# First causal step by halves of queries, fills on ScalarE, and four items moved in the local steps of an attention block

## The chip, the cores and the metric

The kernel runs on one core of a Trainium2 chip. The metric is the device time of one execution in microseconds (us); the median of several runs counts. The engines are TensorE (PE in the profile, PEld its weight loads), VectorE (DVE), ScalarE (ACT), GpSimd (POOL) and SyncE (SP, here only a queue for DMAs). Each runs its own instruction stream in order and waits for others through semaphores.

## The reference, cut to what matters

The input x is [2, 1024, 128] in f32. Four stages follow each other, each with a residual and a layernorm in front:

```python
x = x + causal_attention(_layernorm(x), W, b)            # 16 heads of 8, 1024 x 1024 causal, scale 1/sqrt(8)
x = x + quantised_linear(_layernorm(x), wq, ws, bias)    # int8 rows, 128 x 128
x = x + local_attention(_layernorm(x), ...)              # rmsnorm, 16 heads of 64, windows of 128 keys + 32 top-k keys
x = x + quantised_linear(_layernorm(x), wq, ws, bias)
```

The causal attention is softmax(q k^T / sqrt(8) + mask) v for 2 batches and 16 heads. The change touches its first step (batch 0, heads 0 to 3) and the order of some items in the local attention.

## The kernel before

**Causal part.** The 32 pairs of batch and head are worked in 8 steps (`STEPS_A`) of four heads. A step has three parts. *Maxima* (`maximum`, 22 units, L1586 on): TensorE computes scores with queries on partitions and adds the causal mask; VectorE reduces them to the negated row maximum (L953). Units 0 to 5 belong to query tiles 0 to 3 (the first half of queries), units 6 to 21 to tiles 4 to 7, one head each. The results go through a ring of two double banks of PSUM (`turn_free`): a unit waits until the unit two before it is drained. *Rows*: VectorE splits the maxima into three bf16 parts (`split_maxima`), TensorE turns them, VectorE copies them (`copy_rows`), and three DMAs write them as rows 72 to 74 of the query stack `qst`, against rows of ones in the key stack `kst`. *Scores* (`score`, 38 units, L1631): keys on partitions, the stack of 75 rows, so that the product already has the maximum subtracted; ScalarE takes the exponential (L1391), GpSimd clears what lies above the diagonal (L743), and `weigh` (12 groups, L1652) multiplies with the values into bank 7. Units 0 to 10 and groups 0 to 3 belong to the first half of queries, the rest to the second. Score units rotate over banks 4, 5 and 6.

**Order.** Each engine's order comes from sorting nominal times (`pe_order`, `dve_order`, `act_order`, `pool_order`): `max_time`, `score_time`, `weigh_time` for the causal part, `FIRST_AT` for the projections of batch 1 among the maxima of step 0, `B_PE`, `B_ACT`, `B_DVE`, `B_POOL` for a local step (16 steps, one for each window of 128 queries of each batch) and `F_SECOND` for the stage of the second batch between local steps. The times matter only for the order, and each engine executes it in that order. In step 0 all scores come after all maxima and rows; step 1's first maxima stand between.

**Start.** VectorE makes the layernorm of batch 0 in two halves, with a square root on ScalarE for each (L1266). TensorE makes q and k of the first four heads in three copies (L1565), which VectorE and ScalarE split into bf16 parts, and SyncE loads them into the stacks of step 0 (L655, L657). The full projections of batch 0 and, among the maxima of step 0, of batch 1 (L1542, L1545) follow. ScalarE has a fixed stream for this (from L1342 on) and takes its first exponential only behind it. `keep_busy` (L1526) issues matmuls whose result nobody reads: one of 512 columns ahead of each of the 22 maxima of step 0, six ahead of the rows' turn, six ahead of the first score. SyncE issues the loads for step 1, waits for the rows of step 0, and then issues the loads for step 2.

**A local step.** `pg` and `p0` to `p3` turn the probabilities (L1799), with banks 4 and 5 used in turn, so `p1` needs ScalarE's copy of `pg` (L1447). `s0` to `s2` are the scores of the next step (L1784), `g` and `w0` to `w3` the products with values, `q`, `k`, `v` the projections of the step after the next, `out` the output projection.

## Time and profile before

| what | us |
|---|---|
| three runs, median (lowest to highest) | 618.91 (616.62 to 619.54) |
| the profiled execution | 614.38 |
| its span | 612.4 |
| mean granted TensorE clock, share of full | 0.973 |

| engine | busy us | share of the span |
|---|---|---|
| TensorE | 561.5 | 92% |
| VectorE | 442.9 | 72% |
| ScalarE | 406.0 | 66% |
| GpSimd | 240.6 | 39% |

The start takes some 20 us, the causal steps run until about 290 us, the local steps from there to 600. The granted clock is a share of TensorE's full rate of 2.4 GHz: 0.50 means 1.2 GHz. Engines overlap, so a busy share alone names no bound; the idle time ahead of an instruction and what ended it does.

### The profile page before, as it was taken

What the parts mean: (1) busy time and instruction counts of PE and PEld (TensorE: products, weight loads), DVE (VectorE), ACT (ScalarE), POOL (GpSimd) and SP (SyncE); (2) the same over time, 40 slices, a digit from 0 to 9 for tenths busy, and PEclk for the clock granted to TensorE, in tenths of its full rate; (3) what the DMA queues carried; (4) which work ended last, traced back from release to release, by engine and by line L of the source; (5) the groups of instructions that cost most, each with busy time, mean ns of one, the idle gap of its engine ahead of it and who ended that gap; (6) DMA issues with size and microseconds to landing.
All of it is one profiled execution on the core that took longest, in us unless ns stands there. A gap on an engine that the chain in (4) does not pass through costs nothing.

```text
span 612.4 us, 13347 instructions
## 1 busy us (share of the span) xinstructions
PE 561.5 (92%) x4840; PEld 349.3 (57%) x4840; DVE 442.9 (72%) x1263; ACT 406.0 (66%) x902; POOL 240.6 (39%) x470
## 2 busy tenths in 40 slices
PE   6898999999999898999988999999999999999973
PEld 2453434444444343423556777687778778777753
DVE  5777678788789988868477768469936667567565
ACT  4862567676667675798465677766567777677762
POOL 2253525132232443515021856874234353352422
PEclk8898699999999999999998999999999999999988
DMA  3340504154504140000000000000000000000000
GB/s 106 90 60 23 66 3 65 17 88 138 71 20 61 26 56 3 2 1 2 2 2 1 2 2 2 1 2 2 2 1 2 2 19 2 2 19 2 1 19 17
DMA packets 14565, 15.27 MB, mean 25 GB/s; under 512 B 2878, under 2 KB 10049, under 8 KB 14501
## 3 DMA queue, kind: packets, MB, share of 16 engines
q1 hardware_dynamic: 13951, 14.17, 12.4%
q8 instruction: 38, 0.62, 0.4%
q10 hardware_dynamic: 550, 0.26, 0.2%
q14 instruction: 26, 0.21, 0.1%
HBM read 3.67 MB, written 1.05 MB: 8 GB/s over the span
## 4 chain that ended last, share of the span: by engine, by line
PE 64%; DVE 18%; ACT 10%; issue 4%; POOL 3%; DMA 1%; POOLq 0%; DVEq 0%; ACTq 0%
PE PS L1652 9%; PE PS L1608 8%; PE PS L1631 7%; PE PS L1762 6%; DVE neg L953 5%; PE PS L1784 5%; PE PS L1799 4%; PE PS L1831 4%; PE PS L1758 4%; PE PS L1840 3%; PE PS L1822 2%; ACT pr L1471 2%; PE PS L1611 2%; ACT probs L1391 2%; DVE sums L1177 1%
## 5 line engine op out<-in xcount | busy, mean ns | idle before, releaser
L1391 ACT ACTIVATE probs<-PS 128x512 f32<-128x512 f32 (+1 forms) x304 | 156.7, 579 | 86.8 <-PE PS L1631 86.2
L953 DVE TENSOR_REDUCE neg<-PS 128x1 f32<-128x640 f32 (+7 forms) x176 | 174.1, 1025 | 39.0 <-PE PS L1611 38.1
L743 POOL TENSOR_SCALAR_AFFINE_SELECT probs<-probs 128x128 f32<-128x128 f32 (+2 forms) x176 | 60.2, 347 | 146.2 <-ACT probs L1391 141.1
L1471 ACT ACTIVATE pr<-pr,nmin 128x160 f32<-128x160 f32 x256 | 88.0, 419 | 25.7 <-DVE nmin L1165 25.7
L1608 PE MATMUL PS<-kst,qst 72*128 72x512 bf16 (+3 forms) x384 | 99.0, 336 | 6.5 <-DVE neg L953 4.8
L1631 PE MATMUL PS<-qst,kst 75*128 75x512 bf16 (+3 forms) x384 | 97.4, 334 | 3.0 <-ACT probs L1391 2.6
L1165 DVE CUSTOM_DVE_ANT_0 pr<-PS,masks 128x160 f32<-128x160 f32 x256 | 65.0, 319 | 24.9 <-PE PS L1784 24.6
L1652 PE MATMUL PS<-probs,va 128*9 128x512 f32 (+3 forms) x768 | 75.0, 492 | 2.9 <-ACT oT L1405 2.8
L1177 DVE TENSOR_REDUCE sums<-pr 128x6 f32<-128x960 f32 (+1 forms) x48 | 49.9, 1040 | 36.9 <-ACT pr L1471 36.1
L1608 PEld LDWEIGHTS PS<-kst,qst 72*128 72x128 bf16 x384 | 34.1, 100 | 52.3 <-DVE neg L953 25.1
L861 POOL TENSOR_TENSOR pr<-pr,inv 128x768 f32<-128x768 f32 (+1 forms) x42 | 56.5, 1344 | 0.0
L1631 PEld LDWEIGHTS PS<-qst,kst 75*128 75x128 bf16 x384 | 32.6, 100 | 39.2 <-ACT probs L1391 25.4
L860 POOL TENSOR_TENSOR prg<-pr,inv 128x192 f32<-128x192 f32 (+1 forms) x42 | 20.3, 482 | 87.3 <-DVE inv L1179 87.1
L1611 PE MATMUL PS<-causal,identb 128*128 128x128 bf16 x256 | 53.6, 224 | 0.0
L1784 PE MATMUL PS<-kT,qT 64*128 64x160 f32 x512 | 45.0, 317 | 0.7 <-DVE vg L1136 0.7
L1450 ACT ACTIVATE pT<-PS 128x512 f32<-128x512 f32 x64 | 36.1, 594 | 12.6 <-PE PS L1799 12.6
L1799 PE MATMUL PS<-ident,pr 128*128 128x128 f32 x256 | 38.0, 285 | 3.7 <-ACT pgT L1447 3.0
L1784 PEld LDWEIGHTS PS<-kT,qT 64*128 64x128 f32 x512 | 37.3, 193 | 6.5 <-issue 5.6
L1831 PE MATMUL PS<-pT,vw 128*64 128x128 f32 x512 | 38.2, 282 | 0.2 <-ACT pT L1450 0.2
L1762 PE MATMUL PS<-hT,wq 128*128 128x128 f32 x256 | 36.9, 287 | 0.3 <-ACT probs L1391 0.3
L1840 PEld LDWEIGHTS PS<-wo,boT 128*128 128x128 f32 x256 | 30.8, 192 | 10.1 <-issue 6.6
L1611 PEld LDWEIGHTS PS<-causal,identb 128*128 128x128 bf16 x256 | 25.4, 99 | 18.8 <-issue 2.4
(212 smaller groups left out, 849.9 us busy)
## 6 DMA issues: line engine op xcount, KB each, us to landing
qst<-parts SPq DMA_DIRECT2D x63, 64.0 KB
kst<-parts SPq DMA_DIRECT2D x63, 64.0 KB
out_dram<-xs SPq DMA_DIRECT2D x3, 256.0 KB, 2.2
qst<-partsr SPq DMA_DIRECT2D x6, 96.0 KB
kst<-partsr SPq DMA_DIRECT2D x6, 96.0 KB
xs<-in_L_attn_a_x_dram SPq DMA_DIRECT2D x2, 256.0 KB, 3.5
xs<-in_L_attn_a_x_dram SPq DMA_DIRECT2D x1, 512.0 KB, 6.1
wk<-in_L_attn_b_w_k_dram SPq DMA_DIRECT2D x1, 512.0 KB, 5.2
```

Source lines behind the costliest of these rows:

```text
L953: dve.tensor_reduce(neg[:, q % 2, h0:h0 + nh, t], src, X, ALU.max, negate=True).then_inc(max_drained, 1)
L1165: ins = dve.tensor_tensor_reduce(pr[par][:, h0 + h], PS[:, slot + h % 2, KEYS * (h // 2):KEYS * (h // 2 + 1)], masks[at[0]][:, at[1]], 1.0 ...
L1391: act.activation(probs[:, at % PROB_SLOTS, 0:nh * wide], PS[:, SCORE_BANK[q, u], 0:nh * wide], ACT.Exp).then_inc(exped, 1)
L1471: ins = act.activation(pr[par][:, h], pr[par][:, h], ACT.Exp, bias=nmin[:, par, h:h + 1], scale=-1.0)
L1608: mm = pe.matmul(PS[:, bank, at:at + ws], qst[i][0:ROWS, h, P * t:P * (t + 1)], kst[i][0:ROWS, h, s0:s0 + ws], start=True, stop=not last_p ...
L1611: mm = pe.matmul(PS[:, bank, at + ws - P:at + ws], identb[:], causal[:], start=False, stop=True)
L1631: mm = pe.matmul(PS[:, bank, n * wide:(n + 1) * wide], kst[i][0:MROWS, h0 + n, P * j:P * (j + 1)], qst[i][0:MROWS, h0 + n, lo_:lo_ + wide] ...
L1652: mm = pe.matmul(PS[32 * h:32 * h + VCOLS, 7, lo_ - BANK * c:BANK], va[:, q // GROUPS, q % GROUPS, j, h], probs[:, s, (h % per) * wide:(h ...
L1762: mm = pe.matmul(bank[:, P * r:P * (r + 1)], (wq if name[0] == "q" else wk)[:, c:c + P], h, start=True, stop=True)
L1784: mm = pe.matmul(PS[:, slot + half, KEYS * k:KEYS * (k + 1)], qT[rows, par, h0 // 2 + k], kT[rows, par, h0 // 2 + k], start=True, stop=True)
L1799: mm = pe.transpose(bank[:, P * r:P * (r + 1)], src, ident[:])
L1831: mm = pe.matmul(out_of(s, g, r), vw[:, s % 2, 4 * g + r], pT[:, 4 * g + r], start=False, stop=True, skip_group_check=True)
```

## The change

In step 0 the rows are made for each half of queries by itself:

- The maxima of a half are split by VectorE (`split_maxima(0, half)`), and TensorE turns each head's and each query tile's three parts alone (16 turns of 128 x 3 for each half) straight onto partitions 96 to 98 of PSUM. ScalarE copies them onto the same partitions of `qst[0]`. Step 0 needs no copy by VectorE and no DMA of rows, and its scores contract over 99 rows. Rows 64 to 95 of the stacks must hold zeros for this: ScalarE fills both stacks of step 0 with two activations right behind its first one, and SyncE waits for them before it loads the ones (one load more).
- Score units 0 to 10 and their exponentials move among the last maxima of step 0, with masks on GpSimd; weigh groups 0 to 2 stand ahead of step 1's first maximum, group 3 after its fifth.
- The fillers ahead of maxima 6 to 21 of step 0, ahead of the rows' turn and ahead of the first score are left out.
- The turn of the FFN weight moves behind the projections of batch 1; ScalarE loads the table of the exponential behind the first rows.
- Batch 1's last split on GpSimd moves into the ordered list, its statistics on VectorE into the waits of the split of batch 0.
- Local steps: `s0` of the next step goes ahead of `p1` (with ScalarE's copy of `p1` and VectorE's part of `s0`), and for batch 1 the turns of h (`ht0`, `ht1`), the scorer (`sc0`) and the broadcast of the picks (`sp`, `pk`, `oh`) come later.

```diff
+FIRST_ROW = 96
+FIRST_HALF = [t for t, *_ in MAX_UNITS].index(TILES // 2)
+FIRST_SCORES = [PROB_GROUPS[g][0] for g, *_ in PROB_UNITS].index(1)
 def score_time(q, u):
+    if q == 0 and u < FIRST_SCORES:
+        return MAX_START + 16.0 + 0.5 * u
 def weigh_time(q, g):
+    if q == 0 and g < HALF:
+        return STEP_START - 4.5 + 1.5 * g
...
-            "ht0": (3, 9.1), "hc0": (3, 9.65), "ht1": (3, 12.7), "hc1": (3, 13.2), "sc0": (3, 14.5), "sv0": (3, 15.4), ...
+            "ht0": (3, 11.6), "hc0": (3, 12.0), "ht1": (3, 13.5), "hc1": (3, 14.1), "sc0": (3, 15.2), "sv0": (3, 16.1), ...
-            "sp": (6, 3.5), "pk": (6, 3.9), "oh": (6, 4.2), ...
+            "sp": (6, 5.0), "pk": (6, 5.3), "oh": (6, 5.5), ...
-B_PE = [("pg", 0.0), ("p0", 0.45), ("p1", 0.95), ("s0", 1.5), ("s1", 2.5), ...
+B_PE = [("pg", 0.0), ("p0", 0.45), ("s0", 0.95), ("p1", 1.6), ("s1", 2.5), ...
-B_ACT = [("pg", 0.5), ("p0", 1.0), ("p1", 1.6), ("e0a", 3.3), ...
+B_ACT = [("pg", 0.5), ("p0", 1.0), ("p1", 2.2), ("e0a", 3.0), ...
-B_DVE = [("s0", 2.2), ...
+B_DVE = [("s0", 1.7), ...
-FIRST_AT = [("v", (0, 0), 2.0), ("v", (0, 1), 3.5), ("wq", 0, 5.0), ("hT", (1, 0), 5.6), ("hT", (1, 1), 6.6), ("q", (1, 0), 8.0),
-            ("q", (1, 1), 9.5), ("k", (1, 0), 11.0), ("k", (1, 1), 12.5), ("v", (1, 0), 14.0), ("v", (1, 1), 15.5)]
+FIRST_AT = [("v", (0, 0), 2.0), ("v", (0, 1), 3.5), ("hT", (1, 0), 5.0), ("hT", (1, 1), 6.0), ("q", (1, 0), 8.0),
+            ("q", (1, 1), 9.3), ("k", (1, 0), 10.6), ("k", (1, 1), 11.9), ("v", (1, 0), 13.2), ("v", (1, 1), 14.5), ("wq", 0, 15.3)]
...
+    items += [(max_time(0, FIRST_HALF + 2) - 0.05, "a", "half", (0, 0)), (max_time(0, NM), "a", "half", (0, 1))]
...
+            sp.wait_ge(first_filled, 2)
             for i in range(STACKS):
                 sp.dma_start(kst[i][ROWS:MROWS], over(onesb[:, None], [PARTS, QUAD, SEQ])).then_inc(k_ones_in, 16)
+            sp.dma_start(kst[0][FIRST_ROW:FIRST_ROW + PARTS], over(onesb[:, None], [PARTS, QUAD, SEQ])).then_inc(k_ones_in, 16)
             load(1)
-            load_rows(0)
             load(2)
...
-            pool.wait_ge(neg_chain, 4)
-            first_low(1)
...
             act.activation(trial[:], ident[0:1, 0:1], ACT.Sqrt)
+            for stack in (qst[0], kst[0]):
+                act.activation(stack[64:FIRST_ROW].rearrange("p h s -> p (h s)").bitcast(F32).rearrange("p (a b) -> p a b", b=P),
+                               over(ident[64:FIRST_ROW, None], [FIRST_ROW - 64, QUAD * SEQ // 2 // P, P]), ACT.Copy, scale=0.0).then_inc(first_filled, 1)
...
+            def take_first_rows(half):
+                r = RING["half", (0, half)]
+                act.wait_ge(first_turned_rows, half + 1)
+                for two in range(2):
+                    act.activation(qst[0][FIRST_ROW:FIRST_ROW + PARTS, 2 * two:2 * two + 2, BANK * half:BANK * (half + 1)],
+                                   PS[FIRST_ROW:FIRST_ROW + PARTS, 2 * (r % 2) + two, :].bitcast(BF16).rearrange("p (h s) -> p h s", h=2),
+                                   ACT.Copy).then_inc(first_rows, 1)
...
             for i in range(BATCH):
                 if i == 1:
+                    for k in range(2):
+                        first_turned(1, k)
+                    take_first_rows(0)
                     act.wait_ge(w64_in, 16)
                     act.activation(wbf[:], w64[:, :, 0], ACT.Copy).then_inc(w_cast, 1)
-                    act.activation(wqT[:], ready(act, ("wq",))[:, 0:P // 2].bitcast(BF16), ACT.Copy).then_inc(taken_by(("wq",)), 1)
-                    for k in range(2):
-                        first_turned(1, k)
+                    act.activation(trial[:], ident[0:1, 0:1], ACT.Exp)
...
+            def first_rows_of(half):
+                r = RING["half", (0, half)]
+                turn_free(r)
+                pe.wait_ge(neg_chain, 4 * half + 4)
+                for h in range(QUAD):
+                    for t in range(HALF):
+                        mm = pe.transpose(PS[FIRST_ROW:FIRST_ROW + PARTS, 2 * (r % 2) + h // 2, 0:BANK].bitcast(BF16)[:, BANK * (h % 2) + P * t:BANK * (h % 2) + P * (t + 1)],
+                                          nfirst[:, half, :, h, t], identb[:])
+                mm.then_inc(first_turned_rows, 1)
...
                 if k == NM:
-                    if q == 0:
-                        pe.wait_ge(bank_taken[7], PROJECT_USES[7])
-                        keep_busy(6)
-                if q == 0:
+                if q == 0 and k < FIRST_HALF:
                     keep_busy(1, 2 * s)
...
+                rows = MROWS if q > 0 else FIRST_ROW + PARTS
-                if (q, u) == (0, 0):
-                    keep_busy(6).then_inc(kept_busy, 1)
+                if q == 0 and u in (0, FIRST_SCORES):
+                    pe.wait_ge(first_rows, 2 if u == 0 else 4)
```

## Rows read from the trace of the kernel before

**Rows 1.** The page, first part: busy us, share of the span, instructions of each engine.
```profile
PE 561.5 (92%) x4840; PEld 349.3 (57%) x4840; DVE 442.9 (72%) x1263; ACT 406.0 (66%) x902; POOL 240.6 (39%) x470
```

**Rows 2.** Windows: stretch, length, each engine's busy us (instructions), clock, DMA share, GB/s.
```profile
80.00:110.00 30.00, 29.16 (x238) 12.99 (x235) 24.09 (x30) 20.40 (x41) 12.23 (x27) 1.00 0.27 41
410.00:430.00 20.00, 19.75 (x201) 16.23 (x197) 17.77 (x56) 15.27 (x37) 8.84 (x9) 1.00 0.01 2
```

**Rows 3.** Timeline of ScalarE: start, duration, line, operation [idle before <- releaser].
```profile
4.41 0.42 ACT L1255 ACTIVATE brows_t<-brows 3x128 f32<-3x128 f32 x1 [0.52 <-DMA brows<-in_L_attn_a_b_dram]
5.62 0.20 ACT L1266 ACTIVATE root_t<-root_t 128x4 f32<-128x4 f32 x1 [0.28 <-DVE root_t L895]
...
23.29 0.21 ACT L1266 ACTIVATE root_t<-root_t 128x8 f32<-128x8 f32 x1 [0.77 <-DVE root_t L936]
...
48.84 1.28 ACT L1391 ACT_TABLE_LOAD   x1
```

**Rows 4.** Groups of ScalarE by form: line, tiles, shapes, count | busy us, mean ns.
```profile
L1408 ACT ACTIVATE xqT<-PS 128x1024 bf16<-128x1024 bf16 x2 | 2.0, 1020 | 0.8 <-PE PS L1674 0.8
L1408 ACT ACTIVATE xqT<-PS 128x512 bf16<-128x512 bf16 x3 | 1.8, 597 | 4.2 <-PE PS L1674 4.2
```

**Rows 5.** Timeline of VectorE, 21 to 58 us.
```profile
21.04 0.86 DVE L934 BATCH_NORM_STATS2 raw<-xs 128x6 f32<-128x128 f32 x4
...
24.29 2.67 DVE L953 TENSOR_REDUCE neg<-PS 128x4 f32<-128x512 f32 x3
...
37.36 1.69 DVE L953 TENSOR_REDUCE neg<-PS 128x1 f32<-128x640 f32 x2 [0.64 <-PE PS L1611]
...
47.72 4.61 DVE L953 TENSOR_REDUCE neg<-PS 128x1 f32<-128x1024 f32 x4 [0.22 <-PE PS L1611]
...
53.02 0.19 DVE L965 TENSOR_TENSOR nparts<-nrest,nparts 128x32 bf16<-128x32 f32 x1
...
54.03 3.65 DVE L953 TENSOR_REDUCE neg<-PS 128x4 f32<-128x512 f32 x4 [0.25 <-PE PS L1611]
```

**Rows 6.** Timeline of TensorE, 32 to 73 us.
```profile
32.94 0.23 PE L1855 MATMUL PS<-identb,wbf 128*128 128x128 bf16 x1 [1.34 <-ACT wbf L1361]
...
42.04 1.07 PE L1542 MATMUL PS<-ahT,wT 128*128 128x512 f32 x2
...
51.26 1.47 PE L1526 MATMUL PS<-causal,identb 128*128 128x512 bf16 x6 [0.25 <-DVE neg L953]
...
60.22 0.57 PE L1631 MATMUL PS<-qst,kst 75*128 75x512 bf16 x1
...
68.86 1.06 PE L1631 MATMUL PS<-qst,kst 75*128 75x512 bf16 x2
...
71.03 1.90 PE L1652 MATMUL PS<-probs,va 128*9 128x512 f32 x8
```

**Rows 7.** Timeline of TensorE in step 1: weigh group 0, and groups 1 to 3.
```profile
101.68 1.04 PE L1652 MATMUL PS<-probs,va 128*9 128x512 f32 x8
...
104.94 1.48 PE L1652 MATMUL PS<-probs,va 128*9 128x384 f32 x24
```

**Rows 8.** Windows at either level of the granted clock (third from the end).
```profile
26.70:29.60 2.90, 2.90 (x13) 1.38 (x12) 1.22 (x2) 2.90 (x7) 1.28 (x2) 0.50 0.09 15
30.00:57.00 27.00, 23.10 (x142) 12.72 (x141) 21.83 (x27) 13.56 (x34) 13.30 (x13) 1.00 0.26 38
64.00:74.70 10.70, 10.70 (x44) 4.70 (x45) 5.99 (x7) 5.48 (x12) 7.00 (x14) 0.52 0.58 72
```

**Rows 9.** TensorE's waits, 300 to 612 us: us in total, times, longest.
```profile
PE PS L1799 <- ACT pgT L1447: 3.0, 12, 0.3
PE PS L1701 <- POOL hn L796: 1.1, 1, 1.1
PE PS L1799 <- POOL pr L861: 0.9, 1, 0.9
PE PS L1712 <- DVE indexf L1116: 0.4, 1, 0.4
```

More of the change, by code:

```diff
@@ L303 @@
         COUNT[_name, _at] = len(COUNT)
+        RING[_name, _at] = len(RING_KEYS)
+        RING_KEYS.append((_name, _at))
+    elif _name == "half":
         RING[_name, _at] = len(RING_KEYS)
@@ L708, in first_rest, with first_low @@
                                            ALU.subtract).then_inc(rest_made[i][side], 1)
-            def first_low(i):
-                for side in range(2):
+            def first_low(i, sides=range(2)):
+                for side in sides:
                     for k in range(2):
@@ L921, in _, with second_stats @@
                 first_rows(k)
+            def second_stats(ts):
+                chain(*[dve.bn_stats(raw[:, t], xs[:, 1, t]) for t in ts])
             dve.wait_ge(x_in[2], 16)
-            chain(*[dve.bn_stats(raw[:, t], xs[:, 1, t]) for t in range(HALF)])
+            second_stats(range(2))
             dve.wait_ge(bcolr_copied, 2)
@@ L1481, in _ @@
             for what, name, at in ACT_ORDER:
-                if what == "a":
+                if name == "half":
+                    take_first_rows(1)
+                elif what == "a":
                     (exponential if name == "exp" else copy_out)(*at)
@@ L1509, in turn_free @@
                         taken(pe, before)
+                    elif before[0] == "half":
+                        pe.wait_ge(first_rows, 2 * before[1][1] + 2)
                     else:
```

94 lines of the change are left out of this document (58 added, 36 removed), and 4 rows, old and new, of the table F_SECOND.

## Prediction

> **What bounds the kernel now.** I read the tenths on the page first, then TensorE's share by stretch, then the first 75 us engine by engine, then the waits of the local steps. TensorE is busy for 92% of the span [rows 1], 29.2 of 30 us in the causal steps and 19.75 of 20 in the local ones [rows 2]. So TensorE's instruction stream is the path almost everywhere, and a change pays if it takes work or a wait out of that stream. The exception is the start, up to about 69 us. From 24.3 us VectorE's maxima of step 0 set the pace, until the last group (4.61 us from 47.72) ends at 52.33. Then the maxima are split (the last part ends at 53.21), turned, copied and stored as rows by DMA, and the first scores run only at 60.22 [rows 5, 6]. Score 11, the first of the second half of queries, runs at 68.86, 16.5 us after the last maximum. From there TensorE is full.
>
> I therefore work out when score 11 runs in the changed kernel, and how much TensorE work is then left; all that follows moves with it.
>
> **Start: two fills on ScalarE.** They stand between the trial and the biases, and each writes 2048 elements per partition. A copy of 1024 takes 1.02 us, of 512 0.60 us [rows 4], so another 1024 add 0.85 and a fill takes 1.87, two about 3.7 (overlapping a little). They run from 3.8 to 7.45 and the biases start there, not at 4.41. The first square root now follows at 8.35, not at 5.62 [rows 3]. VectorE's first rows, the turns and all products wait for it: +2.7 us with nothing beside it. If fills cost less, because only 32 partitions are written, it would be +1.5; not less, as the elements per partition set the row's price.
>
> By the Trainium skill (ScalarE: Activation LUTs, "What ACT_TABLE_LOAD costs") an activation with immediate operands takes 186 ns and 0.833 ns per element. That makes 1.89 us a fill, and this case's two rows have the same slope (0.83); the same page counts a second penalty for a reload only, which the fills don't cause.
>
> **Statistics of batch 1.** They leave the stretch on VectorE from 21.04 to the square root at 23.29 [rows 3, 5] for its earlier waits on ScalarE. But that square root can't run before ScalarE has made the first queries and their high parts (22.5 in the old time). That gives 0.7, not the whole 2.2. First maximum: 24.29+2.7-0.7 = 26.3, +2.0.
>
> **First half of the rows.** The order is maxima 6 and 7, the 16 turns, maxima 8 and 9, where maximum 9 needs ScalarE to have emptied the turned rows. The split costs VectorE 0.84 (as at 52.37 to 53.21). Six fillers of 512 columns take 1.47 us [rows 6], so a turn of 128 streams for about 0.06: 1.0 for 16, 2.0 at the lower clock. ScalarE empties them in two copies of 1024 elements, 2.0 [rows 4]. VectorE idles about 2.3. In return the wait for the FFN weight's turn (1.34 on TensorE at 32.94 [rows 6]) goes. Maximum 9 comes at about 40.4 where a pair began at 37.36: +3.0.
>
> **The rest of step 0.** 16 fillers at 0.22 go (3.5 us of TensorE), but the six projections, 1.07 us each [rows 6], stay between the same maxima: I count the pace of maxima 9 to 17 as before (10.4 us). Then scores 0 to 10 stand between maxima 17 and 21. They need ScalarE, whose batch 1 work ends at 48.84 today [rows 3]. In the change it starts its queries later by the fills, the rows and the table load (1.3, now at about 40) and has 8.9 us of work: free at about 51.4. Score 2 uses the bank that ScalarE frees last, and scores 3 and on each wait for an exponential (0.54 apart), so maxima 19 to 21 take 5.4 instead of 4.6. Last maximum ends at 56.4, +4.1.
>
> **From there to score 11.** Split 0.84, half turns 1.1, then weigh 0, 1, 2 (1.04, and about 1.2 of the 1.48 that the three smaller groups take [rows 7]), and only then step 1's first maximum; VectorE idles 3 us, since TensorE stands in these weighs. Ten maxima of step 1 follow (9.1 us: four take 3.65 [rows 5], the wider ones at step 0's pace), and 0.6 for two handovers between engines. Sum 13.9 against 16.5: score 11 at 70.3, +1.4. The copy of the second rows (2.0 on ScalarE) and its exponentials lie beside this.
>
> **What is left behind score 11.** Weighs 0 to 3 are done: 1.04+1.48 = 2.5 us of TensorE less (before, weigh 0 runs at 71.03, in 1.90 at the lower clock [rows 6]).
>
> **The clock.** The granted clock was at the lower of its two levels in four stretches up to 75 us (two stand in [rows 8]): about 3 us each at 9.3, 26.7 and 57.4, after TensorE had idled or had worked in short pieces, and 10.7 us from 64.0. Of the last, 5.8 us lie behind score 11 and cost 2.9. In the changed kernel TensorE works in short pieces from 60 to 70 (0.3 us per maximum of about 0.9), so I expect the lower level when the full stretch begins. Three of four stretches lasted about 3 us, so I take 3.2 us, costing 1.6 (bounds: 0, and 10.7/2 = 5.3).
>
> The Trainium skill (TensorE: Matmul & The Clock Gate, "Loop structure matters more than you think") says that idling TensorE sends it to the slower clock and dense work brings it back. Three of the four rows agree; the stretch at 64.0 was full of matmuls throughout and stayed at the lower clock. By the rule the kernel without fillers is also open to a fall at 34 to 50: that is rival B.
>
> Causal part: +1.4-2.5-2.9+1.6 = **-2.4** (bounds -6 to +6: fills 1.5 to 2.9, clock 0 to 5.3, and 2 us either way on score 11).
>
> **Later loads.** SyncE no longer stands in the wait for the rows, so the 18 loads for step 2 follow step 1's at once instead of behind the rows; step 2's maxima come much later, so nothing. The last split of batch 1 moves on GpSimd from 53 to among the masks (4.5 us; GpSimd is at 39% [rows 1], and these parts are loaded behind step 1's scores): nothing.
>
> **Local steps.** In 12 steps TensorE stands 0.25 us for ScalarE's copy of the picked probabilities before the second turn, 3.0 in all [rows 9]. The step's scores (8 to 12 matmuls, some 0.6 us) now stand there; they wait for nothing, and ScalarE's copy of the moved turn comes before weigh 1 with over 1 us to spare. I take 2.5 of 3.0, since the reordered exponentials may make a late one elsewhere. The first turn of batch 1's h waits 1.1 for GpSimd; moved 2.5 us back it doesn't: 0.8 (its readers come later too). The broadcast of the picks waits 0.4 for VectorE; 1.5 us later it doesn't: 0.3. Sum **-3.6** (bounds -5.5 and, if these moves make waits of their own, +1).
>
> **The sum.** -2.4-3.6 = **-6.0 us**. The profiled execution took 614.38 (span 612.4 and 2.0 around it); the three runs' median is 618.91, 4.5 above it. I apply the change to the median: 613. Within 0.5% (3.1 us) a measurement of this kernel can't be told from no change.
>
> **Rivals.** *A, the long clock stretch comes back.* When score 11 starts the full work, the lower clock lasts 10.7 us again: 5.3 instead of 1.6, so 613+3.7 = 616.6. For: it happened once in just this place. Against: three short ones.
>
> *B, slower: without fillers the clock falls under the maxima.* Place: 34 to 50. Today TensorE is at the full clock from 30 to 57 [rows 8] with a filler ahead of each of step 0's maxima. If it falls once the 16 are gone, six projections take 1.07 more each, and maxima 9 to 17 wait for them: +6.4. They delay ScalarE and score 11 equally, and the long stretch behind it costs 3.7 more: 613+6.4+3.7 = 623. It decides if the lower level covers more than three of the six (+3.2: no gain left besides the local steps' with A). For: every earlier fall followed thin work. Against: with projections between them TensorE's work stays almost gapless until 48 us.
>
> *C, the local moves give nothing.* The copy of the turned probabilities on ScalarE, now between the scores' halves, makes its exponentials late by what the turn gained: 613+3.6 = 616.6. For: in 12 steps only 0.25 goes and ScalarE is busy 15 of 20 us [rows 2]. Against: the chain ScalarE to GpSimd to the next step's first turn waits 0.9 us in all [rows 9].
>
> *D, more than forecast.* The start's lower clock at 9.3 (costs 1.7) moves to where TensorE waits for the biases, and the full stretch starts at the full clock (1.6 more), and fills are cheap (1.2): 613-4.5 = 608.5.
>
> **How the numbers follow.** Forecast 0.46 (its own range 610 to 616), A 0.16, B 0.14, C 0.12, D 0.12. The forecast is faster by over 0.5% (below 615.8) in nine of ten, D always, A and C in three of ten, B never: 0.41+0.12+0.09 = 0.62, cut to 0.60 for mishaps outside the list. Slower by over 0.5% (above 622.0): B's upper half and such mishaps, 0.14. Same 0.26. Range 607.5 to 620.5, leaving out the most of B and the end of D.
>
> **What would show it.** ScalarE's first square root at 8.3; VectorE's first maximum at 26.3; last maximum of step 0 at 56.4; 3 us of VectorE idle behind it; score 11 at 70.3; a clock stretch of about 3 us behind that; the wait for the picked copy gone from the waits and local steps shorter by 0.2 each. The forecast is wrong if score 11 runs after 74, if the clock stays at the lower level for over 6 us behind it or falls between 34 and 50, or if causal steps 1 to 3 take longer than today.

## The result, and the profile after

The changed kernel takes 626.52 us (median of 4 runs, 625.11 to 628.49) against 618.19 of the kernel before (4 runs, 616.62 to 619.54): ratio 1.0135, 95% interval 1.0097 to 1.0173. It is slower by 8.3 us; 613.0 had been forecast, and the time lies above the forecast's range of 607.5 to 620.5. In all that follows, runs more than 1.5% above the fastest of their kernel count as slow and are left out of the ratios. The profiled execution took 625.11 us, its span is 623.4, the mean granted clock 0.957 (before 614.38, 612.4 and 0.973).

Landmarks of the two traces, with the forecast's where it gave one. "Gather" is the first of the eight f32 turns of a causal step's outputs on TensorE (line 1730 of the kernel after); its time marks the end of the step. Two values of the forecast are worked out from its terms: the first maximum of step 1 (56.4+0.84+1.1+2.24 = 60.6) and the first gather (that of before less the 2.4 us of the causal part).

| us from the span's start | before | forecast | after |
|---|---|---|---|
| first maximum | 24.29 | 26.3 | 26.52 |
| last maximum of step 0 ends | 52.33 | 56.4 | 58.55 |
| first maximum of step 1 | 54.03 | 60.6 | 66.16 |
| score 11 | 68.86 | 70.3 | 76.36 |
| gather of step 0 | 98.98 | 96.6 | 107.82 |
| gather of step 3 | 185.38 | | 193.96 |
| first output of the local steps | 341.53 | | 353.32 |
| last output | 601.49 | | 612.45 |

The loss is complete at 107.82 (8.84 us). From there to 194 both kernels keep the same pace (28.7 a step, 8.6 apart). Up to the first output 3.2 more come, and between first and last output 0.8 go back (259.96 before, 259.13 after). Most of the 3.2 is of this execution: the granted clock fell once more from 221 to 232, where no work was changed. Such a fall begins between 206 and 223 in 12 of the 15 profiled kernels below, among them e1 and e12, whose work there is that of the kernel before. So the trace differs by 11.0 where the medians differ by 8.3.

The page of the kernel after, its first line of busy times and the line of the granted clock in 40 slices (answers [rows 1]):

```profile
PE 572.5 (92%) x4843; PEld 354.8 (57%) x4843; DVE 446.7 (72%) x1266; ACT 412.8 (66%) x909; POOL 240.8 (39%) x470
...
PEclk9879769999999969999998999999999999999988
```

TensorE's share is unchanged, its busy time 11.0 us more with three instructions more. The added time is not idle time but the same matmuls run slower: slices 5 and 6 (62 to 93 us) are at 7 and 6 tenths.

Windows of the kernel after: stretch, length, then busy us (instructions) of TensorE, its weight loads, VectorE, ScalarE, GpSimd, the clock, DMA share, GB/s (answers [rows 2, 8]):

```profile
37.50:44.90 7.40, 6.36 (x29) 3.69 (x30) 3.76 (x7) 4.39 (x6) 0.01 (x1) 0.54 0.55 69
61.50:65.20 3.70, 3.70 (x32) 1.67 (x29) 0.00 (x0) 1.93 (x2) 3.70 (x5) 0.54 0.42 47
71.90:89.20 17.30, 16.77 (x57) 6.22 (x58) 11.61 (x14) 6.13 (x11) 0.00 (x0) 0.51 0.00 1
80.00:110.00 30.00, 29.04 (x194) 12.59 (x193) 21.93 (x28) 18.48 (x37) 12.43 (x28) 0.85 0.13 22
221.00:232.00 11.00, 11.00 (x64) 5.98 (x64) 6.49 (x11) 7.39 (x17) 2.86 (x10) 0.55 0.54 70
```

Between 37 and 90 us three stretches at the lower level (1.2 GHz) stand where the forecast had one short one. In the third TensorE is busy for 16.77 of 17.30 us and stays at 0.51; in the window of [rows 2], 80 to 110, it now ran 194 matmuls where before ran 238.

Timeline of VectorE in the kernel after (start, duration, line, operation, idle before and what ended it; answers [rows 5]):

```profile
26.52 2.91 DVE L982 TENSOR_REDUCE neg<-PS 128x4 f32<-128x512 f32 x3
...
35.11 0.21 DVE L994 CAST nfirst<-neg 128x16 bf16<-128x16 f32 x1
35.36 1.08 DVE L996 TENSOR_TENSOR nrestf<-neg,nfirst 128x16 f32<-128x16 f32 x1
36.47 1.07 DVE L998 CAST nfirst<-nrestf 128x16 bf16<-128x16 f32 x1
37.58 0.18 DVE L1000 TENSOR_TENSOR nfirst<-nrestf,nfirst 128x16 bf16<-128x16 f32 x1
...
41.20 0.82 DVE L982 TENSOR_REDUCE neg<-PS 128x1 f32<-128x640 f32 x1 [1.98 <-PE PS L1673]
...
59.64 1.08 DVE L1000 TENSOR_TENSOR nfirst<-nrestf,nfirst 128x16 bf16<-128x16 f32 x1
...
66.16 6.68 DVE L982 TENSOR_REDUCE neg<-PS 128x4 f32<-128x512 f32 x7 [4.84 <-PE PS L1673]
```

Timeline of GpSimd beside it, and then its two like groups in the kernel before:

```profile
33.01 4.51 POOL L739 TENSOR_TENSOR parts<-rest,parts 128x512 bf16<-128x512 f32 x4
...
59.55 2.27 POOL L739 TENSOR_TENSOR parts<-rest,parts 128x512 bf16<-128x512 f32 x2
```

```profile
30.54 4.50 POOL L717 TENSOR_TENSOR parts<-rest,parts 128x512 bf16<-128x512 f32 x4
...
53.29 4.50 POOL L717 TENSOR_TENSOR parts<-rest,parts 128x512 bf16<-128x512 f32 x4 [6.58 <-DVE nparts L965]
```

Timeline of TensorE in the kernel after (answers [rows 6]):

```profile
12.63 3.73 PE L1618 MATMUL PS<-ahT,wTr 128*96 128x512 f32 x4 [0.69 <-ACT ahT L1359]
...
18.27 1.96 PE L1618 MATMUL PS<-ahT,wTr 128*96 128x512 f32 x4 [1.06 <-ACT ahT L1359]
...
38.54 1.87 PE L1635 MATMUL PS<-identb,nfirst 128*3 128x128 bf16 x16 [2.91 <-DVE neg L982]
...
61.79 3.76 PE L1715 MATMUL PS<-probs,va 128*9 128x512 f32 x21
...
76.36 1.06 PE L1694 MATMUL PS<-qst,kst 99*128 99x512 bf16 x2
```

Read these timelines together. Four operations on 16 elements per partition should take 0.2 us each, as the last of a split did in [rows 5] on 32 elements. Two of them took 1.08 and 1.07, and they end at 36.44 and 37.54, where the second-last and the last of GpSimd's four subtractions (1.13 each from 33.01) end. The four subtractions at 33.01 are batch 0's last parts. In the kernel before they ran at 30.54, when VectorE had no split to make. Batch 1's waited there (`pool.wait_ge(neg_chain, 4)`) until VectorE's split was done (53.21, then 53.29). The change takes out this wait (see the diff) and gives the first split none. TensorE stands still for 2.91 us: the turns wait for the split, and for the bank that maximum 6, which VectorE takes behind the split, must leave (in e5, where the split is short, 1.07 of the 2.91 remain). The half's turns then run at the lower clock (1.87 for 16, about 1.0 forecast). At 59.64, beside batch 1's parts, it happens again, the weighs behind it run at the lower clock too (the 24 matmuls take 4.0, from 61.55), and VectorE waits 4.84 us for its next maximum.

The Trainium skill (SBUF — State Buffer, "SBUF: two separate sides") says that VectorE, for an operation with two inputs there or in its two-port mode, and GpSimd take one pair of ports in turn, each for a whole instruction. The trace agrees: both slow operations end with a subtraction of GpSimd.

Timeline of ScalarE in the kernel after (answers [rows 3]):

```profile
3.90 1.91 ACT L1290 ACTIVATE qst<-ident 32x2048 f32<-32x2048 f32 x1
5.72 1.89 ACT L1290 ACTIVATE kst<-ident 32x2048 f32<-32x2048 f32 x1
7.63 0.42 ACT L1293 ACTIVATE brows_t<-brows 3x128 f32<-3x128 f32 x1
8.46 0.19 ACT L1304 ACTIVATE root_t<-root_t 128x4 f32<-128x4 f32 x1
...
40.45 1.93 ACT L1353 ACTIVATE qst<-PS 3x1024 bf16<-3x1024 bf16 x2 [4.57 <-PE PS L1635]
```

The fills are as forecast; 32 partitions cost what 128 do, and so do 3 (1.93 for two copies of 1024).

### The profile page after: what moved, and what is told of

Same layout as the page of the kernel before. It is cut to its first block, busy times and chain, and to the rows that moved or that the text cites. A ratio compares the mean times of both kernels' runs of the same rounds, so it can differ in the third digit from the quotient of the medians.

```text
span 623.4 us, 13362 instructions
## 1 busy us (share of the span) xinstructions
PE 572.5 (92%) x4843; PEld 354.8 (57%) x4843; DVE 446.7 (72%) x1266; ACT 412.8 (66%) x909; POOL 240.8 (39%) x470
## 4 chain that ended last, share of the span: by engine, by line
PE 65%; DVE 17%; ACT 11%; issue 4%; POOL 2%; ACTq 0%; POOLq 0%; DVEq 0%
PE PS L1715 9%; PE PS L1670 8%; PE PS L1694 8%; PE PS L1825 6%; PE PS L1847 6%; DVE neg L982 6%; PE PS L1862 5%; PE PS L1894 4%; PE PS L1821 4%; PE PS L1903 3%; ACT pr L1520 3%; PE PS L1885 2%; PE PS L1673 2%; DVE sums L1211 1%; PE PS L1730 1%
## 5 line engine op out<-in xcount | busy, mean ns | idle before, releaser
L1670 PE MATMUL PS<-kst,qst 72*128 72x512 bf16 (+3 forms) x384 | 103.0, 349 | 7.0 <-DVE neg L982 5.0
L1694 PE MATMUL PS<-qst,kst 75*128 75x512 bf16 (+7 forms) x384 | 99.8, 341 | 2.5 <-ACT probs L1440 1.7
L1715 PE MATMUL PS<-probs,va 128*9 128x512 f32 (+3 forms) x768 | 77.4, 505 | 3.1 <-ACT oT L1454 2.3
L1694 PEld LDWEIGHTS PS<-qst,kst 75*128 75x128 bf16 (+1 forms) x384 | 33.1, 101 | 39.6 <-ACT probs L1440 24.5
L879 POOL TENSOR_TENSOR prg<-pr,inv 128x192 f32<-128x192 f32 (+1 forms) x42 | 20.3, 484 | 85.1 <-DVE inv L1213 85.0
L1847 PE MATMUL PS<-kT,qT 64*128 64x160 f32 x512 | 48.9, 321 | 1.0 <-DVE vg L1170 1.0
```

The costliest lines, as they stand in the source:

```text
L1670: mm = pe.matmul(PS[:, bank, at:at + ws], qst[i][0:ROWS, h, P * t:P * (t + 1)], kst[i][0:ROWS, h, s0:s0 + ws], start=True, stop=not last_p ...
L1694: mm = pe.matmul(PS[:, bank, n * wide:(n + 1) * wide], kst[i][0:rows, h0 + n, P * j:P * (j + 1)], qst[i][0:rows, h0 + n, lo_:lo_ + wide], ...
L1715: mm = pe.matmul(PS[32 * h:32 * h + VCOLS, 7, lo_ - BANK * c:BANK], va[:, q // GROUPS, q % GROUPS, j, h], probs[:, s, (h % per) * wide:(h ...
L1847: mm = pe.matmul(PS[:, slot + half, KEYS * k:KEYS * (k + 1)], qT[rows, par, h0 // 2 + k], kT[rows, par, h0 // 2 + k], start=True, stop=True)
```

## The experiments

Two theories at first. *Clock:* the split slowed by GpSimd and the thin work without fillers leave TensorE idle, the clock falls, and the lower clock makes the loss. *Order:* the fills, the weighs ahead of step 1's maxima and the split itself cost it, and the clock only follows. The kernels of a group (e1 to e4, e5 to e8, e9 to e12, e13 to e15) ran on the same chip with runs of the kernel before. The ratio is the one recorded with its interval, not the quotient of the two medians; for e13 and e15, with four runs each, the quotients are 0.993 and 0.987.

| kernel | median us | before beside it | ratio (95%) |
|---|---|---|---|
| e1 local moves alone | 616.21 | 619.40 | 0.9952 (0.9920 to 0.9983) |
| e2 causal part alone | 631.07 | 619.40 | 1.0178 (1.0109 to 1.0246) |
| e3 two fills alone | 622.52 | 619.40 | 1.0055 (1.0013 to 1.0097) |
| e4 after + fillers | 619.32 | 619.40 | 0.9989 (0.9949 to 1.0029) |
| e5 after, splits free of GpSimd | 617.69 | 618.20 | 1.0017 (0.9986 to 1.0048) |
| e6 after, weighs late | 621.22 | 618.20 | 1.0060 (1.0022 to 1.0099) |
| e7 after, fills on GpSimd | 624.64 | 618.20 | 1.0112 (1.0056 to 1.0169) |
| e8 e4 to e7 together | 615.21 | 618.20 | 0.9942 (0.9903 to 0.9981) |
| e9 e8, fills in pieces on ScalarE | 614.07 | 618.06 | 0.9921 (0.9886 to 0.9956) |
| e10 e9, step 0's scores sooner | 614.64 | 618.06 | 0.9953 (0.9919 to 0.9987) |
| e11 e10 without step 1's fillers | 617.42 | 618.06 | 0.9975 (0.9935 to 1.0016) |
| e12 turn of local steps alone | 618.62 | 618.06 | 0.9993 (0.9956 to 1.0030) |
| e13 before without 16 fillers | 611.86 | 616.22 | 0.9880 (0.9816 to 0.9944) |
| e14 e4 and e5 together | 615.18 | 616.22 | 0.9980 (0.9937 to 1.0023) |
| e15 before + local moves + fillers in step 1 | 608.33 | 616.22 | 0.9842 (0.9790 to 0.9894) |

### Which part loses: e1, e2, e3

e1 is the kernel before with only the five lines of local times of the diff; e2 is the kernel after without them; e3 is the kernel before with only this:

```diff
             act.activation(trial[:], ident[0:1, 0:1], ACT.Sqrt)
+            for stack in (qst[0], kst[0]):
+                act.activation(stack[64:96]..., over(ident[64:96, None], ...), ACT.Copy, scale=0.0).then_inc(first_filled, 1)
...
+            sp.wait_ge(first_filled, 2)
```

> The kernel before with only the four moves in the local steps. Theory (the traces of the two kernels): between the first and the last output of the local steps the changed kernel gains 0.8 us (11.8 late at the first, 11.0 at the last), since the wait of 0.25 goes but the scores, now in two pieces, take 0.1 to 0.3 more: this kernel is 0 to 1.5 us faster than before. Rival (my prediction's step): 3.6 us faster.

> The changed kernel without the moves in the local steps. Theory: the whole loss is in the causal part, so it is 9 to 11 us slower than before. Rival: the moves in the local steps share the loss, then under 6 us slower than before.

> The kernel before with the two fills on ScalarE and SyncE's wait for them, nothing else (the zeros are never read). Theory: the start is on the path, the first maximum comes 2.7 to 3 us later than 24.3, and the time is 3 us longer, plus or minus what the granted clock does with the shifted start. Rival: the delay is absorbed before the first score, under 1 us.

The parts add up: 0.9952 and 1.0178 make 1.013. The causal part loses all of it; the fills alone cost 3.1 us (0.8 to 6.0 by the interval), and in e3's trace the first maximum comes 3.3 later (27.62). So some 3 of the 11 us of the causal part are the fills, and 8 are left for the rest. e1 gains 3.2 us by the medians, more than its theory (0 to 1.5), while its trace gives the 0.9 between the outputs; see the account of the clock below.

### Which mechanism: e4 to e7

```diff
 # e4: fillers (keep_busy(columns of 512, bank)) where TensorE idles
+                if half == 0:
+                    free(("q", 1, 0))
+                    keep_busy(12, 4)
                 turn_free(r)
+                if half == 1:
+                    keep_busy(14, 2 * (r % 2))
...
+                if q == 1 and k < 12:
+                    keep_busy(2, 2 * s)
 # e5: GpSimd's last subtractions wait until VectorE has split
             first_rest(0)
+            pool.wait_ge(neg_chain, 4)
             first_low(0)
...
                 elif name == "low":
+                    pool.wait_ge(neg_chain, 8)
 # e6: weigh_time of step 0's first half
-        return STEP_START - 4.5 + 1.5 * g
+        return STEP_START + 0.6 + 1.3 * g
 # e7: the two fills as memsets on GpSimd
+            for n, stack in enumerate((qst[0], kst[0])):
+                pool.memset(stack[64:FIRST_ROW]..., 0.0).then_inc(first_filled, 1)
```

> The changed kernel with fillers on TensorE where it idles or works thinly: 12 ahead of the first half's turns, 14 ahead of the second half's, 2 ahead of each of the first 12 maxima of step 1. Nobody reads their results. Theory (the clock): the stretches at the lower clock from 37, 61 and 72 us go or shrink from 27 to under 10 us, score 11 comes about 4 us earlier, and the kernel gains 7 to 10 us, so it ends near the time of before. Rival (the order alone, VectorE waits for weighs and splits): the clock stretches go but the time changes by under 3 us.

> The changed kernel with GpSimd's last parts of the splits (batch 0 and batch 1) held back until VectorE has split the maxima of the first and the second half. Theory: VectorE's instructions of 0.2 us took 0.5 to 1.1 beside GpSimd's subtractions, so the splits go from 2.6 and 2.1 us to 0.85 each, and the last maximum and score 11 come 2 to 3 us earlier; the clock may keep part. 2 to 4 us faster than the changed kernel. Rival: the splits keep their length, so their time was their own.

> The changed kernel with weigh groups 0 to 2 placed among step 1's maxima 5 to 9 and not ahead of its first. Theory: VectorE's first maximum of step 1 comes 3 to 4 us earlier (62.5 for 66.2), TensorE does the weighs while it waits for VectorE, and score 11 comes 3 to 4 us earlier: 3 to 5 us faster than the changed kernel. Rival: the lower clock stays longer, and under 1 us is left.

> The changed kernel with the two fills written by GpSimd as memsets (it is idle there from 4.4 us) instead of by ScalarE. Theory: ScalarE's biases start at 4.4 again, VectorE's first maximum comes at 23.5 to 24 for 26.5, and the kernel is 3 us faster than the changed one. Rival: GpSimd's memsets slow VectorE's statistics at the start, under 1 us is left.

**e4** removes no work and adds some 50 matmuls that nobody reads, and takes 0.9989 of the time before, 9 us less than the kernel after by the ratios. No stretch at the lower level is left from 31 to 200 us. Its windows at the places of the stretches of after:

```profile
37.50:44.90 7.40, 6.28 (x40) 3.07 (x39) 5.29 (x7) 5.65 (x9) 0.06 (x1) 1.00 0.54 69
...
71.90:89.20 17.30, 16.87 (x109) 6.51 (x108) 15.18 (x20) 10.54 (x20) 1.69 (x5) 1.00 0.00 0
```

In the same 17.3 us 109 matmuls ran instead of 57. The gather of step 0 comes at 100.33 (after 107.82), and score 11 at 74.28, 2 us sooner where 4 had been expected.

**e5** brings the split to its size and gains as much in time (1.0017). VectorE in e5:

```profile
35.19 0.18 DVE L998 TENSOR_TENSOR nrestf<-neg,nfirst 128x16 f32<-128x16 f32 x1
35.40 0.18 DVE L1000 CAST nfirst<-nrestf 128x16 bf16<-128x16 f32 x1
...
59.80 4.82 DVE L984 TENSOR_REDUCE neg<-PS 128x4 f32<-128x512 f32 x5 [3.15 <-PE PS L1675]
```

So GpSimd's subtractions alone made 1.08 of 0.18. TensorE stands still ahead of the half's turns for 1.07 instead of 2.91:

```profile
36.57 1.06 PE L1637 MATMUL PS<-identb,nfirst 128*3 128x128 bf16 x16 [1.07 <-DVE neg L984]
```

The stretch at 37 is gone and step 1's first maximum comes at 59.80, where the forecast's terms gave 60.6 with an idle time of 3 (here 3.15). But the clock still falls when the full stretch begins, with TensorE full throughout:

```profile
64.00:82.00 18.00, 17.09 (x61) 6.16 (x59) 13.05 (x14) 6.57 (x12) 0.00 (x0) 0.53 0.01 1
```

Score 11 ran at 70.01 (forecast 70.3), and still the gather came at 100.95: what the forecast's own picture gives (96.6), with its short clock stretch replaced by one that reaches 11.6 us behind score 11 (5.8 for 1.6).

**e6** gains 4.6 us against after, and moves the gather from 107.82 to 103.42. Step 1's first maximum comes at 62.83, as expected (62.5). But score 11 does not come sooner: 77.26, 0.9 later than in the kernel after, where 3 to 4 sooner had been expected. What this execution gains stands in the clock: one stretch from 59.8 to 73.5 in place of the two from 61.7 and from 71.9 to 89.

**e7** came out as its rival said: the fills left ScalarE, the first maximum did not move (26.62), and the ratio's gain on the kernel after (1.4 us) lies within the intervals. GpSimd and VectorE in e7:

```profile
4.46 1.80 POOL L725 MEMSET qst<- 32x2048 f32 x1
...
5.55 0.74 DVE L921 TENSOR_SCALAR root_t<-mv 128x4 f32<-128x4 f32 x1
...
6.78 2.00 DVE L929 TENSOR_SCALAR xn<-xs,mv,rstd 128x128 f32<-128x128 f32 x4
```

VectorE's operations took 0.74 and 2.00 beside the memsets, 0.17 and 1.12 without them: the same contention at another place, and it ate the 2 us.

### Are the causes one or several: e8, e9, e14

e8 is e4 to e7 in one kernel; e14 is e4 and e5; e9 is e8 with the fills on ScalarE again, in pieces of 512 between its other work and not ahead of the biases:

```diff
             first_root_of(0, 0, slice(0, HALF))
+            fill(range(2))
...
+            fill(range(2, 3))
             first_root_of(1, 0, slice(HALF, TILES))
...
             first_weights()
+            fill(range(3, 8))
```

> The changed kernel with all four: fillers where TensorE works thinly, GpSimd held back from the splits, weighs 0 to 2 among step 1's maxima, fills on GpSimd. Theory (four causes that add up: clock 7, splits 3, weighs 3, fills 3): the end of step 0 comes 13 to 15 us earlier than in the changed kernel (93 to 95 for 107.8) and the time is 5 to 8 us under the kernel before (0.987 to 0.992). Rival: they overlap, and it ends where the one with fillers alone ended, within 0.5% of before.

> As the kernel with all four (fillers, GpSimd held back, late weighs), but the fills are made by ScalarE in eight pieces of 512 elements where it waits at the start, not by GpSimd; the ones of step 0's stack at rows 72 to 74 are loaded later. Theory: GpSimd's memsets cost VectorE 1.4 us (0.17 became 0.74, 1.1 became 2.0), which goes; first maximum at 23.5 (24.8 there) and 1 to 2 us faster than that kernel, 0.990 of before. Rival: the pieces delay ScalarE by as much, no difference.

> The changed kernel with GpSimd held back from the splits and with the fillers of e4_busy. Theory: the two overlap (the slow split made the idle time that brought the clock down at 37), so together they give 9 to 10 us against the changed kernel and not 7 and 7: 0.995 to 1.000 of before, first maximum of step 1 at 59 to 60. Rival: they add up to 14 us, 0.991.

e14 takes 0.9980, not less than e4 (0.9989) or e5 (1.0017) beyond their intervals, and step 1's first maximum comes at 62.55 as in e4 (62.56). So the two gains don't add up. That is not a clean proof of one cause: the 26 fillers ahead of the turns last some 5.7 us themselves (at 0.22) and hide how long the split takes, which may be why the first maximum did not come at 59 to 60 as expected. e8 and e9 reach 0.994 and 0.992, less than the 0.987 to 0.992 and about the 0.990 that had been expected. The gather comes at 98.00 and 100.26, against 98.98 before, and not at 93 to 95, though every known cost of the causal part is taken out; both kernels carry the 50 fillers of e4. e9's first maximum comes at 25.57, later than e8's 24.81 and not at 23.5; whether its pieces are any better than e8's memsets these runs don't tell. The local moves alone make 0.995 (e1), so the halves of queries in this form bring at most 0.3%, which these runs don't tell from nothing.

### Is score 11 the landmark: e10, e11

```diff
+def sooner(x):
+    return 0.03 + (x - 0.27) * 0.961 / 0.721 if x < 0.991 else x
...
+    if q == 0:
+        return start_a(q) + STEP_A * sooner(SCORE_AT[u])     # and the same for WEIGH_AT
```

> As e9_pieces, with scores 11 to 37 and weighs 4 to 9 of step 0 moved to earlier places in the order, score 11 right behind the first maxima of step 1 and not behind its twelfth, and one filler ahead of a maximum for two. Theory: what is left of the loss is a hole, since the second half's scores kept the places that suited the rows by DMA, and TensorE has only maxima and weighs for 10 us. With the hole filled score 11 runs at 58 to 60 for 72, the end of step 0 comes 4 to 7 us earlier, the time is 0.980 to 0.986 of before. Rival: VectorE's maxima of step 1 become late by as much, gather unchanged, within 0.5% of e9_pieces.

> As e10_early1 without fillers in step 1. Theory: the scores are themselves enough work to hold the clock, so within 1 us of e10_early1. Rival: a stretch at the lower clock of 3 us or more comes back between 60 and 80, and it is 2 to 5 us slower.

In e10 score 11 runs at 63.60, 10.6 us before that of e9, and the gather comes at 100.40, no sooner (e9 100.26). In e11, without step 1's fillers, a stretch at the lower clock returns at 61, as its rival said (the times of the two are not told apart by their intervals); score 11 is at 64.34 and the gather again at 100.40. What time was won ahead is given back behind it, as e10's rival said. TensorE in e10:

```profile
85.68 0.31 PE L1675 MATMUL PS<-identb,nparts 128*96 128x128 bf16 x1 [1.59 <-DVE nparts L1011]
```

TensorE stands 1.59 us for the split of step 1's maxima, and from 85 to 92 it is at the lower level, worth 3.4. So the time of score 11 alone doesn't set the gather: step 1's maxima on VectorE and the clock have a say, and these two runs don't divide it between them.

### The local steps: e12

```diff
-B_PE = [("pg", 0.0), ("p0", 0.45), ("p1", 0.95), ("s0", 1.5), ...
+B_PE = [("pg", 0.0), ("p0", 0.45), ("s0", 0.95), ("p1", 1.6), ...
```

with ScalarE's and VectorE's times of the same line, and no item of batch 1 moved.

> The kernel before with only the moved turn in the local steps (TensorE's, ScalarE's and VectorE's part), none of the three items of batch 1. Theory: plain local steps take 16.50 for 16.62 and those with an FFN item 17.9 for 17.6, since the scores in two pieces cost 0.13 to 0.3 against a wait of 0.25: first to last output within 1 us of before's 259.96, time within 0.3% of before. Rival: the timed gain of the four moves together (0.5%) is the turn's: 0.5% faster.

The wait for the picked probabilities goes as forecast, from twelve steps to one. Waits of TensorE in the kernel after, 300 us to the end (waiting, releaser: us, count, longest; answers [rows 9]):

```profile
PE PS L1862 <- ACT pgT L1496: 0.3, 1, 0.3
```

But a plain step gets only 0.12 us shorter (16.62 to 16.50), and a step beside the FFN stage 0.30 longer (17.62 to 17.92). In the kernel after, TensorE in such a step:

```profile
501.81 0.66 PE L1862 MATMUL PS<-ident,pr 128*128 128x128 f32 x4 [0.24 <-ACT xqT L1457]
502.39 1.09 PE L1847 MATMUL PS<-kT,qT 64*128 64x160 f32 x12
503.41 0.66 PE L1862 MATMUL PS<-ident,pr 128*128 128x128 f32 x4
504.00 1.09 PE L1847 MATMUL PS<-kT,qT 64*128 64x160 f32 x12
505.01 1.10 PE L1885 MATMUL PS<-pgT,vg 64*64 64x128 f32 x32
```

The same step in the kernel before:

```profile
491.58 1.14 PE L1799 MATMUL PS<-ident,pr 128*128 128x128 f32 x8 [0.24 <-ACT xqT L1408]
492.65 1.90 PE L1784 MATMUL PS<-kT,qT 64*128 64x160 f32 x24
494.49 1.10 PE L1822 MATMUL PS<-pgT,vg 64*64 64x128 f32 x32
```

The same 8 turns and 24 scores take 2.91 us (491.58 to 494.49) in two blocks and 3.20 (501.81 to 505.01) in four, with no wait in either: by this, each of the two added changes between the kinds of matmul costs some 0.15 (an estimate from this place). Where there was a gap of 0.25 the split pays for most of it; where there was none it is a loss. By the interval e12 is no change. From the first to the last output its trace takes 262.46, not within 1 of 259.96: one step takes 26.53 for 23.46, in which TensorE waits 2.0 for the picks' indices (0.4 before) and the clock falls once more. The two steps that hold the moved items of batch 1 take 37.93 before, 37.77 in e12 and 37.44 with the items moved: 0.3 for them, where 1.1 was forecast.

### The fillers and the kernel's own clock: e13, e15

e13 is the kernel before with fillers for the first six maxima only; e15 is the kernel before with the local moves and fillers in step 1, where its long stretch at the lower clock stands [rows 8]:

```diff
 # e13
-                if q == 0:
+                if q == 0 and MAX_UNITS[k][0] < HALF:
                     keep_busy(1, 2 * s)
 # e15
                 if q == 0:
                     keep_busy(1, 2 * s)
+                if q == 1 and k < 12:
+                    keep_busy(2 if k < 5 else 1, 2 * s)
```

> The kernel before without the 16 fillers ahead of maxima 6 to 21 of step 0, nothing else. Theory: the projections between these maxima keep TensorE's work close enough, the clock does not fall between 33 and 50, and since TensorE is relieved of 3.5 us the last maximum ends up to 1 us earlier: within 0.3% of before. Rival (my rival B): the clock falls there, the last maximum ends 3 us or more later, 0.5 to 1% slower.

> The kernel before with the moves in the local steps, and fillers ahead of the first 12 maxima of step 1 (two each ahead of the first five, then one). Theory: before itself loses 5 us in the stretch at the lower clock from 64 to 75; with it gone and 1 to 2 us paid for fillers the time is 0.988 to 0.992 of before, as good as the best with halves. Rival: TensorE is full there, the fillers cost what the clock gives, as the local moves alone (0.995).

e13 is not slower but faster, 0.9880: neither its theory (within 0.3%) nor its rival. In its profiled execution (617.24, the longest of its four runs) the clock did fall where rival B had placed it, and the stretch at 64 was not there:

```profile
35.70:39.10 3.40, 3.40 (x11) 1.57 (x10) 2.13 (x3) 0.67 (x3) 1.30 (x2) 0.50 0.56 67
...
64.00:74.70 10.70, 10.31 (x87) 4.46 (x85) 8.55 (x10) 8.39 (x18) 6.13 (x12) 1.00 0.61 74
```

Its last maximum ends at 53.04 (before 52.33) and its first gather comes at 93.73, 5.3 us before that of the kernel before and the earliest of all kernels here. So leaving out the 16 fillers does not slow the kernel before. The fall at 35.7 is no sure mark of it either: e1, which has all the fillers, shows one from 33.5 to 37.0.

e15 has the lowest median of all, 608.33, below both kernels (its interval and e13's overlap). Window of e15 where the kernel before stood at the lower level:

```profile
64.00:74.70 10.70, 10.40 (x84) 4.89 (x84) 9.39 (x12) 7.61 (x16) 7.22 (x16) 1.00 0.57 69
```

Its gather comes at 96.57 (before 98.98), although 17 matmuls more run ahead of it. Of the 7.9 us between the medians the traces explain 2.4 there and 0.9 in the local steps. The rest lies in other stretches at the lower level; why early fillers should thin them out is open.

### What the clock took in each kernel

Every run has its mean granted clock on record, not only the profiled one. The share that is missing from 1, times the span, is about the time that the lower level cost (a little too much, since idle time of TensorE loses nothing by it). Means of each kernel's runs (the runs of the kernel before beside the changed one have no clock on record, so those beside e1 to e4 serve):

| kernel (runs) | mean clock | taken by the clock, us | the rest, us |
|---|---|---|---|
| before, beside e1 to e4 (25) | 0.969 | 19.4 | 599.2 |
| before, beside e13 to e15 (13) | 0.972 | 17.4 | 599.3 |
| after (4) | 0.955 | 28.0 | 598.7 |
| e1 (10) | 0.971 | 17.6 | 598.3 |
| e4 (10) | 0.979 | 12.7 | 605.8 |
| e5 (10) | 0.967 | 20.3 | 597.8 |
| e13 (3) | 0.984 | 9.5 | 600.8 |
| e14 (10) | 0.984 | 9.8 | 605.6 |
| e15 (4) | 0.989 | 6.5 | 601.7 |

The clock takes 8.6 us more in the kernel after than in the kernel before, and the measured loss is 8.3: what is left of the change without the clock is about nothing, as its costs (for the fills alone, e3's rest is 601.8) and its gains cancel. Of the 8.5 us that e5 gains on the kernel after, 7.7 are the clock's, so the slow split cost little by itself and much by the clock that fell behind it. The fillers of e4 give back 15.3 us of clock and cost 7.1 of TensorE's time. e1's gain is 0.9 without the clock, as in its trace, and 1.8 by the clock. e2, whose rest is 602.6, fits less well (by some 3 us), so smaller differences than that are not told apart by this account.

## Why the prediction was wrong

By its own steps:

- **Start: two fills, the statistics.** Right: 1.91 and 1.89, root at 8.46 (8.35 forecast), first maximum 26.52 (26.3). e3 gives 3 us for the fills where nothing gains the 0.7 of the statistics back.
- **First half of the rows.** The failing term is "the split costs VectorE 0.84". It measured 2.56 (35.11 to 37.76), the second 2.14 to the end of its last operation. The price was read from a row of before, 52.37 to 53.21, while GpSimd was held back by a wait that the change takes out; the place to which the split was moved was not looked up on GpSimd's queue, where batch 0's four subtractions ran. The move of batch 1's last parts was costed at "nothing", by GpSimd's mean share of 39%, and they met the second split. e5 shows that this was all that made the first one slow. Maximum 9 ran at 43.66 for 40.4 (in e5 at 40.19): 1.7 of the 3.3 is the split, the rest the lower clock under turns, maxima and projections.
- **The rest of step 0.** Last maximum 58.55 for 56.4, 2.15 late. From maximum 9 on it took 14.9 where 16.0 had been allowed, so the forecast's price for this part was 1.1 too high and hid a third of the delay.
- **To score 11.** Three weighs were priced at 2.24; they took 4.0 at the lower clock. With 1.3 of the second split, this makes VectorE's idle time 4.84 instead of 3 and the first maximum of step 1 66.16 instead of 60.6; score 11 is 6.1 late. Freed of the slow split, e5 has it at 70.01 for 70.3, but partly by luck: its last maximum ends at 54.79, 1.6 sooner than forecast, and from there it takes 15.2 instead of 13.9, with the lower clock from 64.5 on.
- **The clock.** The second failing term: "three of four stretches lasted about 3 us, so I take 3.2". It lasted from 71.9 to 89.2, and 12.8 us of it lie behind score 11: 6.4 us instead of 1.6. This was rival A's mechanism, at more than its length, and the bound of 10.7 us taken from the longest row was no bound. The rule that the prediction named from the Trainium skill (TensorE: Matmul & The Clock Gate), that dense work brings the clock back, is at odds with this stretch too, as with that at 64.0 before. In e5, where the earlier steps came in time, the stretch was as long (64 to 82): that the trace of before showed a long one at just this place was the better guide than the three short ones. Of the 11.2 us by which the causal part missed (8.84 for -2.4), 6.1 are from score 11 and 5.2 from behind it, 4.8 of them the clock. By the account of all runs, the clock took 8.6 us more where the forecast had it take 1.3 less (-2.9+1.6), and the rest came to some -0.5 where it had -4.7: so of the 14.3 us by which the whole forecast missed, about 9.9 are the clock.
- **Its own signs of being wrong** all came but the last: score 11 after 74 (76.36), the clock low for over 6 us behind it (12.8), a fall between 34 and 50 (37.5). Causal steps 1 to 3 took what they take in the kernel before.
- **Rival B** named the right sign and a place close to the right one (34 to 50; measured 37.5 to 44.9), but its mechanism, the fillers gone, did not make the loss: e13 has a short fall there without them and is faster than before, and in e5, which lacks the same fillers, there is none. What stood there in the kernel after was the idle time of the slow split.
- **Score 11 as the landmark, with TensorE full from there.** It did not hold as a landmark: in e10 10.6 us at it were worth nothing at the gather, and in e6 the gather came 4.4 sooner with score 11 0.9 later. Where it came out as forecast (e5, 70.01) the clock behind it decided.
- **Local steps.** -3.6 forecast, -0.8 measured. The waits went as said (12 to 1); that the moved scores cost nothing did not hold: some 0.3 us per step for the two added changes of kind. Rival C had this result by another mechanism (late exponentials), which the trace doesn't show. e1's ratio gives -3.0 where its trace gives -0.9 between outputs; by the account of all runs the rest is the clock, and whether the moves caused that is open.

What stays open: what exactly brings the clock down or back. From 71.9 TensorE was at work for 16.77 of 17.30 us and stayed at 0.51; in e4, with fillers ahead of it, it stayed at 1.00. But e13 has fewer fillers than the kernel before and lost the stretch at 64 too. And the stretch varies between executions with the same causal work: 6.9 us in e12, 10.7 before, 13.6 in e1. So that the clock took the time is shown, and that idle time or thin work ahead brings it down is the reading that fits e4 and e5, not a proof. Nor was it tried alone what the earlier loads for step 2 do.

## What to carry to other kernels

A short VectorE operation that is moved must be priced at its new place, with GpSimd's queue beside it: 0.18 us became 1.08 there, and the engine that stood still for it was a third one. A wait in the old code may be what kept it short: look for such a wait before it is taken out. Where a profile shows a long stretch at the lower clock in full work, try the kernel with more and with less filler work around it before anything is rearranged: more ahead of it was worth 1.6% by the ratio together with the local moves (e15), less of it 1.2% (e13), each more than the 1.0% that the rearrangement was forecast to gain. Compare the mean granted clock of all runs, not of one trace, and split a difference into the clock's part and the rest. Before waits in a TensorE stream are filled by splitting blocks of like matmuls, weigh the change of kind (0.15 us here) against the wait (0.25).

## What the runs showed of the hardware

- The granted clock was 0.52, 0.51 and 0.53 over 10.7, 17.3 and 18 us of nearly gapless matmuls (before, after, e5), while others ended after about 3 us in similar work (before, 26.7 to 29.6 [rows 8]).
- The first products (line 1618) took 3.73 us for four at 12.63 and 1.96 at 18.27, while the clock is told as 1.00 at both places. There the column didn't tell the rate at which matmuls ran. Windows of the kernel after:

```profile
12.60:16.30 3.70, 3.67 (x5) 1.34 (x6) 2.21 (x8) 1.25 (x6) 0.00 (x0) 1.00 0.01 3
...
18.20:20.30 2.10, 2.03 (x5) 0.95 (x6) 1.81 (x4) 1.09 (x4) 0.00 (x0) 1.00 0.24 66
```

- A memset on GpSimd, which reads nothing, slowed VectorE's operations from 0.17 to 0.74 and from 1.12 to 2.00 us (e7), as did subtractions with two inputs.
- Work that nobody reads made a kernel 9 us faster (e4 against after), and taking such work out made another 4 to 7 us faster (e13 against before).
- The same causal work ran with the lower level for 6.9 us (e12, 64.8 to 71.7), 10.7 (before) and 13.6 (e1, 64.3 to 77.9) at the same place.
